# The prologue of an attention and feed-forward kernel: TensorE kept occupied, the first quad's k projected straight into the score stack, and some set-up work moved

### Which function is being tuned?

```python
def attention(query, key, value, attn_bias, mask, in_proj_w, in_proj_b, out_proj_w, out_proj_b):
    q = (query @ w_q.T + b_q).reshape(B, T, H, D)
    k = (key @ w_k.T + b_k).reshape(B, S, H, D)
    v = (value @ w_v.T + b_v).reshape(B, S, H, D)
    scores = jnp.einsum('bthd,bshd->bhts', q * SCALING, k) + attn_bias[None]
    scores = jnp.where(mask[:, None, None, :], NEG_INF, scores)
    out = jnp.einsum('bhts,bshd->bthd', jax.nn.softmax(scores, axis=-1), v).reshape(B, T, E)
    return out @ out_proj_w.T + out_proj_b

x = x + attention(layernorm(x), ctx, ctx, fside, mask, ...)
x = x + ffn(layernorm(x), w_gate, w_up, w_down)     # silu(gate) * up, then down; operands rounded to FP4
```

### What does the change do?

1. TensorE gets 22 transpositions of the identity ahead of the context's transpositions and 12 more behind those of the weights; their results are not used.
2. The first quad's k is not moved by DMA any more. The columns of the k weights are copied (ScalarE the high part, VectorE the low) into the order of the stack's rows, each head's columns four times over, so that TensorE projects k directly onto the stack's partitions: six matmuls for each pair of heads. In the rows that need `kl`, a sign and a selector made from the identity turn the rounded value into the rest. The biases get to these rows by a small matmul. The 12 DMAs of k fall away, those of q come pair by pair (`first_in`), and the ordinary k of these heads is projected after it, for the planes.
3. The planes of q go out ahead of those of k. ScalarE and VectorE split the values' weights behind the first quad's k; the k of the second half of the heads is projected within step 1.
4. The normalisation of the second batch goes from the prologue to steps 2, 3 and 4; `add_bo` of the first batch goes to steps 6 and 7, that of the second to 10 and 11.

The core of the diff:

```diff
+        k_rest = prob[:, RING - 2:RING, :]
+        sel = k_rest[:, 0, 0:2 * P].rearrange("p (x m) -> p x m", x=2)
...
+        row_is = sb("row_is", [P, 4])
+        k_low_row, k_sign = row_is[:, 1:2], sb("k_sign", [P, 1])
+        b_k4, b_k4_low = sb("b_k4", [P, 2]), sb("b_k4_low", [P, 2])
...
+        w_first_k = k_hl.rearrange("p a (x c m) -> p a x c m", x=2, c=EC)
...
-        def first_rows(eng, qk, part, rows):
+        def first_rows(eng, kk, part, rows):
             for i in rows:
-                for kk in range(2):
-                    for r in range(2):
-                        head = 2 * kk + r
-                        eng.dma_start(stack[64 * r + D * i:64 * r + D * (i + 1), 0, kk, 2 if qk else r, :].bitcast(F32),
-                                      (q_hl, k_hl)[qk][D * head:D * (head + 1), part, :].bitcast(F32)).then_inc(stacked[0], 16)
+                for r in range(2):
+                    head = 2 * kk + r
+                    eng.dma_start(stack[64 * r + D * i:64 * r + D * (i + 1), 0, kk, r, :].bitcast(F32),
+                                  q_hl[D * head:D * (head + 1), part, :].bitcast(F32)).then_inc(first_in[kk], 16)
+        def first_quad_in(eng):
+            for kk in range(2):
+                eng.wait_ge(first_in[kk], 96)
         def stacked_count(quad):
-            return 64 * (quad // SLOTS + 1) + (320 if quad % SLOTS == 0 else 0)
+            return 64 * (quad // SLOTS + (1 if quad % SLOTS else 0))
+        def stack_rows(a, kk):
+            return a[:, 2 * D * kk:2 * D * (kk + 1)].rearrange("p (r d) -> p r d", r=2).unsqueeze(2).to_broadcast([P, 2, 4, D])
+        def in_rows(a):
+            return a.rearrange("p (r i d) -> p r i d", r=2, i=4)
...
+                if m == 0:
+                    first_quad_in(sp)
+                for h in range(0 if m else 1, 2):
...
-            sp.wait_ge(k_high, 1)
+            sp.wait_ge(q_high, 1)
             sp.wait_ge(stack_zero, 1)
-            first_rows(sp, 1, 0, (0, 2))
-            sp.wait_ge(q_high, 1)
-            first_rows(sp, 0, 0, (0, 1))
+            for kk in range(2):
+                first_rows(sp, kk, 0, (0, 1))
+            planes_q(0)
             planes_k(0)
-            planes_q(0)
+            sp.wait_ge(q_plane, 48)
+            sp.wait_ge(stack_zero2, 2)
+            stack_quad(0, 1, 0)
             sp.wait_ge(k_plane, 48)
-            sp.wait_ge(stack_zero2, 2)
             stack_quad(0, 1, 1)
-            sp.wait_ge(q_plane, 48)
-            stack_quad(0, 1, 0)
             sp.wait_ge(tc_ready, 2)
             ctx_of(1)
...
-            low_k(0)
             low_q(0)
             for tt in range(NT):
                 bias_of(0, tt)
                 if tt == 1:
                     rstd_of(1)
+                    low_k(0)
             pool.wait_ge(small_in, 48)
-            for half in range(2):
-                add_bo(0, half)
...
-                    if S_ in (6, 7) and first:
-                        add_bo(1, S_ - 6)
+                    if S_ in (6, 7, 10, 11) and first:
+                        add_bo(0 if S_ < 8 else 1, S_ % 4 - 2)
...
+            act.wait_ge(wk_high, 2)
+            for kk in range(2):
+                for c in range(EC):
+                    last = act.activation(in_rows(w_first_k[:, 0, kk, c, :]), stack_rows(w_kv_high[:, c, 0:P].bitcast(F32), kk), ACT.Copy)
+                last.then_inc(wf_high, 1)
             for i in range(2):
                 take_tx(0, i, (psum[:, 3, :], psum[:, 7, :])[i])
             maskneg(0)
+            def rest_of_k(kk):
+                act.wait_ge(kp_high, kk + 1)
+                act.activation(k_rest[:, kk, :], stack[:, 0, kk, 2, :].bitcast(F32), ACT.Identity, bias=b_k4_low[:, kk:kk + 1],
+                               scale=k_sign[:, 0:1]).then_inc(kp_rest, 1)
+            act.wait_ge(bk_ready, 1)
+            act.wait_ge(kp_ready, 1)
+            act.activation(stack[:, 0, 0, 2, :], psum[:, 6, :], ACT.Identity, bias=b_k4[:, 0:1]).then_inc(kp_high, 1)
+            rest_of_k(0)
             act.wait_ge(bq_ready, 1)
+            take_q(0, 0, psum[:, 0, :])
+            rest_of_k(1)
+            act.wait_ge(q_low, 1)
+            act.wait_ge(stack_zero, 1)
+            first_rows(act, 0, 1, (2,))
             take_k(0, 0, psum[:, 6, :])
-            take_q(0, 0, psum[:, 0, :])
-            act.wait_ge(k_low, 1)
-            act.wait_ge(stack_zero, 1)
-            first_rows(act, 1, 1, (1,))
-            act.wait_ge(q_low, 1)
-            first_rows(act, 0, 1, (2,))
             act.wait_ge(woT_ready, 1)
-            act.activation(w_kv_high[:, :, E:2 * E], psum[:, 1, :].rearrange("p (c e) -> p c e", c=EC), ACT.Copy).then_inc(wv_high, 1)
+            act.activation(w_kv_high[:, :, E:2 * E], psum[:, 7, :].rearrange("p (c e) -> p c e", c=EC), ACT.Copy).then_inc(wv_high, 1)
+            first_rows(act, 1, 1, (2,))
             act.wait_ge(woT_ready, 2)
             act.activation(w_outT.rearrange("p c e -> p (c e)"), psum[:, 3, :], ACT.Copy).then_inc(woT_taken, 1)
             take_q(1, 1, M0)
...
-                    if S_ == 0:
+                    if S_ == (2 if first else 0):
                         take_k(2 * b + 1, 1, M1)
...
+                dve.tensor_copy(in_rows(sel[:, kk, :]), stack_rows(ident, kk)).then_inc(sel_made, 1)
+            dve.tensor_reduce(row_is[:, :], ident.rearrange("p (r i d) -> p i r d", r=2, i=4), op=ALU.add, axis=AX.XY).then_inc(rows_step, 1)
+            dve.wait_ge(rows_step, 1)
+            dve.tensor_tensor(k_sign[:, :], row_is[:, 0:1], row_is[:, 2:3], ALU.add).then_inc(rows_step, 1)
+            dve.wait_ge(rows_step, 2)
+            dve.tensor_tensor(k_sign[:, :], k_sign[:, :], k_low_row, ALU.subtract).then_inc(rows_step, 1)
...
+            dve.wait_ge(bk_made, 1)
+            dve.tensor_copy(b_k4[:, :], psum[:, 2, 0:2])
+            dve.wait_ge(rows_step, 3)
+            dve.tensor_scalar(b_k4_low[:, :], psum[:, 2, 0:2], k_low_row, None, ALU.mult).then_inc(bk_ready, 1)
             for c in range(EC):
                 dve.wait_ge(wk_high, c + 1)
                 dve.tensor_tensor(w_kv_low[:, c, 0:E], psum[:, c, E:2 * E], w_kv_high[:, c, 0:E].bitcast(F32), ALU.subtract).then_inc(wk_low, 1)
+            dve.wait_ge(wk_low, 2)
+            for kk in range(2):
+                for c in range(EC):
+                    last = dve.tensor_copy(in_rows(w_first_k[:, 1, kk, c, :]), stack_rows(w_kv_low[:, c, 0:P].bitcast(F32), kk))
+                last.then_inc(wf_low, 1)
             dve.memset(stack[:, 2, :, :, :].bitcast(F32), 0.0).then_inc(stack_zero2, 1)
+            def stack_k(kk, bank):
+                dve.wait_ge(kp_rest, kk + 1)
+                dve.scalar_tensor_tensor(stack[:, 0, kk, 2, :], bank, k_low_row, k_rest[:, kk, :], ALU.mult, ALU.add).then_inc(kp_stacked, 1)
+            stack_k(0, psum[:, 6, :])
+            high_q(0)
+            dve.wait_ge(kp_ready, 2)
+            dve.tensor_scalar(stack[:, 0, 1, 2, :], psum[:, 2, :], b_k4[:, 1:2], None, ALU.add).then_inc(kp_high, 1)
+            dve.wait_ge(xnext_in, 16)
+            layernorm_stats(1, (0, 1))
+            stack_k(1, psum[:, 2, :])
+            layernorm_stats(1, (2, 3))
             high_k(0)
-            high_q(0)
-            dve.wait_ge(xnext_in, 16)
-            layernorm_stats(1, (0, 1, 2, 3))
             dve.wait_ge(wv_high, 1)
-            dve.tensor_tensor(w_kv_low[:, :, E:2 * E], psum[:, 1, :].rearrange("p (c e) -> p c e", c=EC), w_kv_high[:, :, E:2 * E].bitcast(F32),
-                              ALU.subtract).then_inc(wv_low, 1)
-            layernorm_apply(1, (0, 1, 2, 3))
+            dve.tensor_tensor(w_kv_low[:, :, E:2 * E], psum[:, 7, :].rearrange("p (c e) -> p c e", c=EC),
+                              w_kv_high[:, :, E:2 * E].bitcast(F32), ALU.subtract).then_inc(wv_low, 1)
+            dve.wait_ge(kp_stacked, 2)
             dve.wait_ge(vv_zero, EC + 1)
...
+                    if first and S_ in (2, 3, 4):
+                        layernorm_apply(1, ((0,), (1,), (2, 3))[S_ - 2])
...
+                if quad == 0 and s < 2 and r == 0:
+                    pe.wait_ge(first_in[s], 96)
+                    pe.wait_ge(kp_stacked, s + 1)
...
-                if pos:
+                if pos != (1 if first and w == 0 else 0):
...
+                            pe.wait_ge(wv_low, 1)
...
+                if S_ == 1 and first:
+                    for piece in range(4):
+                        make_qk(1, 1, piece, M1, k_ready)
+                if S_ == 3 and first:
+                    pe.wait_ge(woT_taken, 1)
+                    pe.wait_ge(k_taken, 1)
...
+            def keep_busy(count, bank):
+                for i in range(count):
+                    transposes(bank[:, 0:P], ident[:, :])
             pe.wait_ge(ident_ready, 1)
+            keep_busy(22, psum[:, 6, :])
             pe.wait_ge(ctx_in, 16)
             for i in range(2):
                 make_tc(0, i, psum[:, 4 + i, :])
@@ -1507,30 +1598,45 @@
                 for m in range(4):
```

(46 more changed lines are left out.)

### Where does the old version spend its time?

How to read it: one execution, slowest core, us unless ns; L and a number is a source line. 1 busy time by engine, 2 the same in 40 slices (tenths; PEclk the granted TensorE clock), 3 DMA queues, 4 the chain that set the end, 5 groups by cost and what they waited for, 6 DMA issues and landing times.

```text
span 924.8 us, 20212 instructions
## 1 busy us (share of the span) xinstructions
PE 881.1 (95%) x6772; PEld 705.2 (76%) x6772; DVE 709.4 (77%) x1867; ACT 618.6 (67%) x1119; POOL 534.8 (58%) x501
## 2 busy tenths in 40 slices
PE   6699999999999999999999999989889999999997
PEld 5677777787777777777777776767568888888886
DVE  5767777776767766766776679899479999989984
ACT  2577777776777776777777777787755555555542
POOL 4877966876786786777778557875212222222222
PEclk9899999999999999999999999999999999999999
DMA  6587425343443533435244253600000000000000
GB/s 191 168 217 204 134 46 145 93 106 93 93 127 76 123 107 80 123 90 134 60 115 118 58 134 85 167 31 1 2 1 12 18 18 23 17 17 17 18 18 29
DMA packets 50796, 76.50 MB, mean 83 GB/s; under 512 B 5264, under 2 KB 22032, under 8 KB 50704
## 3 DMA queue, kind: packets, MB, share of 16 engines
q1 hardware_dynamic: 50448, 75.06, 30.5%
q10 hardware_dynamic: 256, 0.26, 0.1%
HBM read 45.16 MB, written 29.36 MB: 81 GB/s over the span
## 4 chain that ended last, share of the span: by engine, by line
PE 81%; ACT 6%; issue 5%; DVE 3%; DMA 3%; SPq 2%; POOL 1%; ACTq 0%; DVEq 0%
PE psum L1232 26%; PE psum L1376 12%; PE psum L1330 11%; PE psum L1583 9%; PE psum L1568 4%; PE psum L1567 4%; PE psum L1566 4%; PE psum L1294 3%; PE psum L1254 2%; ACT att L776 2%; PE psum L1260 2%; ACT att L783 1%; PE psum L1271 1%; DVE att L1093 1%; SPq L400 1%
## 5 line engine op out<-in xcount | busy, mean ns | idle before, releaser
L1093 DVE CUSTOM_DVE_ANT_0 att<-psum,att 128x512 f32<-128x512 f32 x512 | 341.9, 687 | 143.9 <-PE psum L1330 142.1
L618 POOL TENSOR_TENSOR att<-att,neg_max 128x512 f32<-128x512 f32 x308 | 322.3, 1057 | 167.4 <-DVE neg_max L1093 165.0
L1232 PE MATMUL psum<-ident,att 128*128 128x128 f32 x2576 | 379.8, 275 | 23.7 <-ACT att L776 8.2
L1232 PEld LDWEIGHTS psum<-ident,att 128*128 128x128 f32 x2576 | 310.8, 141 | 91.1 <-ACT att L776 30.0
L776 ACT ACTIVATE att<-psum 128x512 f32<-128x512 f32 x512 | 298.5, 599 | 114.9 <-PE psum L1232 110.5
L1330 PE MATMUL psum<-stack 128*128 128x512 f32 x512 | 249.9, 489 | 10.4 <-DMA stack<-q_hl 7.0
L701 POOL TENSOR_TENSOR att<-att 128x704 f32<-128x704 f32 x32 | 61.8, 1931 | 162.8 <-DVE att L1210 162.8
L783 ACT ACTIVATE att<-att,neg_max 128x512 f32<-128x512 f32 x204 | 147.5, 723 | 11.1 <-DVE neg_max L1093 11.0
L1330 PEld LDWEIGHTS psum<-stack 128*128 128x128 f32 x512 | 97.5, 191 | 43.0 <-issue 32.1
L1376 PE MATMUL psum<-att 128*32 128x256 f32 x2048 | 123.8, 382 | 0.0
L1583 PE MATMUL psum<-att 128*128 128x256 f32 x384 | 91.7, 380 | 2.7 <-ACT att L903 2.7
(11 more groups left out here) (105 smaller groups left out, 1083.1 us busy)
## 6 DMA issues: line engine op xcount, KB each, us to landing
stack<-qk_planes SPq DMA_DIRECT2D x124, 192.0 KB, 4.0
qk_planes<-k_hl SPq DMA_DIRECT2D x48, 256.0 KB
qk_planes<-q_hl SPq DMA_DIRECT2D x48, 256.0 KB
att<-in_fside_1xSxS_dram SPq DMA_DIRECT2D x32, 256.0 KB, 3.0
att<-in_ctx_dram SPq DMA_DIRECT2D x8, 512.0 KB, 7.5
out_dram<-att SPq DMA_DIRECT2D x32, 128.0 KB, 1.7
x<-in_x_dram SPq DMA_DIRECT2D x1, 2560.0 KB, 13.2
x<-in_x_dram SPq DMA_DIRECT2D x3, 512.0 KB, 5.4
```

What stands on the lines that cost most here:

```text
L618: pool.tensor_tensor(prob[:, slot, :], prob[:, slot, :], neg_max[:, slot:slot + 1].to_broadcast([P, S]), ALU.subtract).then_inc(less_pool, 1)
L1093: dve.tensor_tensor_reduce(out=prob[:, slot, :], in0=ps_score[:, SCORE_BANK[2 * S_ + r], :], in1=bias_m[:, tt, :], scale=-1.0, scalar=BIG, ...
L1232: return pe.transpose(out_, in_, ident[:, :])
```

### How fast was the old version?

| | |
|---|---|
| median of 3 runs | 926.07 us |
| the profiled execution's own time | 926.77 us |
| its span | 924.8 us |
| PE busy | 881.1 us (95%) |
| PE weight load busy | 705.2 us (76%) |
| DVE busy | 709.4 us (77%) |
| ACT busy | 618.6 us (67%) |
| POOL busy | 534.8 us (58%) |
| PE busy in slices 1 and 2 of 40 (23.1 us each) | 6 and 6 tenths |
| PE busy in the 24 slices behind them | 9 tenths or more |

### What was expected?

Outside its prologue the kernel was taken as bound by TensorE, busy 95% of the span. Gains of 4 + 0.5 + 1 less 1.2 given back made about 4.3 us, so 921.7 us was predicted, range 918.8 to 925.0.

### Faster or slower?

The kernel needs nearly the same time, 0.24% less.

The changed kernel takes 923.19 us (median of 9 runs, 922.92 to 924.73) against 926.18 us of the kernel before on the same chip (median of 9 runs, 924.65 to 927.31). The ratio is 0.9976, with a 95% interval of 0.9967 to 0.9985. The changed kernel's times form two groups: five runs at 922.9 to 923.2 us, all at a mean granted clock of 1.000, and four at 924.5 to 924.7 us, all at 0.998. The profiled execution is one of the second group: 924.68 us, with a span of 922.7 us. That of the kernel before took 926.77 us, above its median, so leads read between the two traces are somewhat larger than those between the medians.

The account below looks back on a forecast made before the run.

Parts of the forecast that it names:

- First score some 4 us earlier, at 23.5 us, the second pair's at 26: Prologue: q's high part at 18.5 us (from 19.0), first score at 23.5, second pair's about 26, some 4 us earlier.
- An occupied TensorE holds the full clock: Prologue: six projection matmuls took 2.91 us early, 1.74 later; with the transpositions about 2 us should be won.
- 0.5 us from the clock in the first steps: First steps: clock share was 0.64 from 25 to 30 us; without such a gap they save about 0.5 us.
- The second quad's wait moves along, with 1 us gained: Second quad's wait for the planes: they start about 5 us earlier, so it moves along and 1 us may go.
- Given back: 1 to 1.5 us for k's projection in step 1 and the normalisation in steps 2 to 4 together: Steps 1 to 4: 1.74 us of projection and 4.22 us of normalisation, charged 1 to 1.5 us, part hidden by planes' wait.
- The strongest way to a slower kernel: First k's chain delays q's high part 4 us, moved VectorE and GpSimd work stalls steps 2 to 11 4 us: about 928.5.
- Nearly all of it lasts: Full stretch behind the prologue, bound by TensorE: nearly all of the summed gain of about 4.3 us should be kept.

### Why was the prediction right in its direction and too large in its size?

Forecast were 921.7 us and a gain of 4.3 us; measured were 923.19 us and a ratio of 0.9976, which is 2.2 us, or 3.0 us between the medians. The time lies within the forecast range, the gain is clearly under the forecast.

**The main cause.** The changed kernel is faster since it reaches its first score at 24.53 instead of 28.75 us, 4.2 us earlier. It gains less than forecast since 2.6 us of that lead are given back by step 16. How much is given back follows from the changed order of the first steps and not from the size of the lead: counted in the starts of VectorE's score tiles, the lead over the kernel before fell from 4.40 us at the first tile to 1.79 us at step 16, from 3.03 to 0.38 us with the 34 unused transpositions taken out, and from 6.32 to 3.65 us with 12 more put into the last idle stretch of the prologue, 2.6 to 2.7 us each time. The kernel before with nothing but the 34 transpositions kept all but 0.1 of its 2.3 us and took 924.26 us, 0.9989 (0.9979 to 0.9999) of the kernel before. The rest of the change, with a lead of 3.0 us by itself, loses nearly all of it again: without the transpositions the changed kernel took 926.17 us, 1.0016 (1.0006 to 1.0027). So the net gain needs the faster clocked prologue on top.

**First score some 4 us earlier, at 23.5 us, the second pair's at 26.** Right in the size that went into the sum: the first score came 4.2 us earlier. But 23.5 us would have been 5.25 us ahead of 28.75 us, so the forecast's 4 us and its 23.5 us do not go together, and the score came 1.0 us later than 23.5 us, at 24.53 us; the second pair's came at 26.68 us. The two causes, fewer row transfers on SyncE's queue and the clock, were both named, and both count: alone they bring the first score tile forward by 3.0 and 2.3 us. What was not foreseen is that the other changes lose 2.6 us again behind the first score.

**An occupied TensorE holds the full clock.** Only in part. In the profiled execution TensorE idles 1.53 us before the first quad's k, and the clock is 0.69 from 15 to 20 us; the two projections there take 2.27 and 2.92 us. With the idle time filled they took 1.63 and 1.89 us, and the first score came at 22.61 us. The changed kernel's runs fall into two groups by their mean clock, 923.0 us at 1.000 and 924.7 us at 0.998, and the 1.7 us between them match the 1.67 us of these projections. That this fall of the clock makes the slower group is inferred: no trace of the faster group exists, five of the nine runs had a mean clock of 1.000 though their instructions are the same, and with the idle time filled six of ten runs still had a mean clock of 0.998, at 923.3 to 923.8 us. The Trainium skill, in "TensorE: Matmul & The Clock Gate", section "What's actually happening", says that the clock goes between 1.2 and 2.4 GHz by how busy TensorE has been of late; the trace agrees, with the fall behind the idle stretch.

**0.5 us from the clock in the first steps.** Near. From 25 to 30 us the granted clock is 1.00 instead of 0.64, and the lead grew by 0.35 us, from 4.40 to 4.75 us, up to the second score tile. What the clock brought behind that cannot be told from the losses there.

**The second quad's wait moves along, with 1 us gained.** Undersized, and one of the waits was another: the last transfer into the planes held up VectorE's cast of q at step 5, not the second quad. Two waits of the kernel before went away, and at these two places the lead grew by 1.65 us (step 5) and 0.94 us (step 8).

**Given back: 1 to 1.5 us for k's projection in step 1 and the normalisation in steps 2 to 4 together.** This is the step that failed. From the second tile of step 1 to the first tile of step 5 the lead fell from 4.28 to 0.68 us, 3.6 us. Of that 1.0 us is k's projection, which lengthened step 1 by that much and no longer did with the projection put back into the prologue. The other 2.8 us, less 0.2 us won back within step 2, are the normalisation. Its four tiles had stood in the prologue for 4.22 us, and I thought that a part of their cost would hide behind the later wait for the planes. In steps 2 to 4 nothing hid it: VectorE had no time to spare there, and TensorE waited 1.80 us for the last two tiles. With the normalisation left out and the prologue's idle stretch filled, the lead stood at 5.67 us through these steps and that wait was gone.

What makes these tiles dear is not their size. In a kernel that normalises 8 of the 256 columns and leaves the rest out, the four tiles still took 2.5 us of lead, and the time was 924.08 us. The tiles end just behind the end of a GpSimd instruction, 0.15 us with 256 columns and 0.03 us or less with 8 (the third tile apart, which starts close to such an end and in both kernels took 0.4 us or less), so they stand for the rest of the GpSimd instruction under way, each of which takes 1.0 to 1.1 us. They meet GpSimd at work because it comes to the first score tiles late and then works from 29.14 to 36.48 us without a pause: two of its bias additions and the low part of k now lie behind the first score (GpSimd's first subtraction starts 3.9 us after VectorE's first tile, where before it followed 0.8 us after it). The cast of k in step 6 also lengthened, from 0.51 to 1.27 us, and the lead lost another 0.8 us there. The Trainium skill, in "SBUF — State Buffer", section "Who interferes with whom", says that VectorE's copies, casts and `tensor_scalar` in a 2-port mode share a port pair with GpSimd, and that whichever comes first blocks the other for its whole instruction. The traces agree: it is these forms which stretch, beside an unstretched score instruction of 0.69 us, and up to the end of GpSimd's instruction. In one place the changed kernel's trace shows more than one instruction's wait: the cast of q in step 13 took 2.20 us and stood for two of GpSimd's, of 1.05 us each. No run took GpSimd's work away, so that GpSimd is what holds them is read from these ends.

The idea of a wait that hides the cost was not wrong altogether. With the normalisation left out, TensorE waited 1.93 us for the second quad next, the lead fell from 6.05 us at the end of step 7 to 3.25 us by step 10, and at step 16 it was no larger than with the normalisation in place (3.65 us). The time fell by 1.0 us between the medians, from 923.35 to 922.33 us.

**The strongest way to a slower kernel.** Stalls in steps 2 to 11 did come, close to the 4 us named: 2.8 us for the normalisation and 0.8 us in step 6. The other half of it, q's high part 4 us late, did not: SyncE issues q's first row at 20.19 us, 1.7 us later than forecast and 1.2 us later than q's high part stood in the kernel before.

**Nearly all of it lasts.** Not quite. The cast of q at step 13 met GpSimd at work, took 2.20 instead of 0.42 us and cost 1.8 us of lead, of which 1.25 us came back by step 16. From there on the lead stayed at 1.8 us, as forecast for the stretch that TensorE binds.

Open are where the clock falls in the runs of 923.3 to 923.8 us with the gap filled, and why the kernel before itself scatters from 923.8 to 926.7 us at one mean clock of 0.996.

### What carries over to other kernels?

A lead that moves all engines alike lasts through a stretch that one engine binds; a lead that is bought by moving work of two other engines into the first steps can be paid back there (2.6 us here), so follow it tile by tile and not by the start of the stretch. When short VectorE work is moved, ask what GpSimd does in the new place: a cast or normalisation can cost the rest of the GpSimd instruction under way, here up to 1.1 us and once 2.2 us, however small it is. And where TensorE is kept occupied for its clock, look at the last idle stretch ahead of the long matmuls: in the two traces filling it made the projections behind it 1.67 us shorter, though the median did not fall (923.35 against 923.19 us).

### What did the runs show of the hardware?

A VectorE `tensor_scalar` of 128x8 took 0.63 and 0.86 us beside GpSimd's `tensor_tensor`, about as long as one of 128x256 in the same place (0.69 and 0.91 us): each ended just behind the end of one GpSimd instruction, though GpSimd's next followed without a pause. A cast of 128x512 took 2.20 us against 0.42 us with GpSimd idle; it let two GpSimd instructions pass. The clock row is not to be read alone: in the kernel before it shows 1.00 from 10 to 15 us, and the six matmuls of k's projection there took 2.91 us against 1.74 us later. Only the durations tell that the clock was low there. And a wait can cost twice: with the normalisation left out, TensorE stood 1.93 us for the second quad, and the granted clock of that stretch fell to 0.92, with transpositions of 1.05 instead of 0.60 us behind it.
